# The second expert layer on tokens sorted by expert, with rows moved by indirect transfers

**Profiler page.** The page is one execution under the profiler, slowest core; times in us unless marked ns, Lnnn a source line. Parts: engine busy times, 40 slices in busy tenths (PEclk is TensorE's granted clock), DMA queues, the critical chain, the costliest instruction groups (busy, mean ns, idle before and its releaser), DMA issues.

```text
span 663.4 us, 9245 instructions
## 1 busy us (share of the span) xinstructions
PE 553.3 (83%) x3844; PEld 339.3 (51%) x3844; DVE 381.8 (58%) x594; ACT 263.4 (40%) x382; POOL 143.9 (22%) x106
## 2 busy tenths in 40 slices
PE   6788798896999998868874657868695999999994
PEld 3556577675555644433321223423564666767674
DVE  4863764535533518796989999997765144220111
ACT  2444643344412234323343314434244566442341
POOL 1112000001000022354464736465003000100000
PEclk9886965567799999997965878988787899999998
DMA  8910000000000000032000010000100000000000
GB/s 301 411 45 1 2 1 2 1 2 0 0 1 1 0 1 0 1 133 121 0 1 0 0 34 0 2 0 0 35 2 1 0 2 1 1 1 0 1 17 16
DMA packets 6233, 18.92 MB, mean 29 GB/s; under 512 B 688, under 2 KB 2352, under 8 KB 5680
## 3 DMA queue, kind: packets, MB, share of 16 engines
q1 hardware_dynamic: 6192, 18.34, 7.5%
HBM read 17.81 MB, written 0.52 MB: 28 GB/s over the span
## 4 chain that ended last, share of the span: by engine, by line
PE 61%; DVE 23%; issue 8%; ACT 4%; POOL 2%; DMA 1%; SPq 0%; DVEq 0%; ACTq 0%; POOLq 0%
PE banks L912 54%; PE banks L927 6%; DVE KM L841 6%; DVE KM L846 3%; ACT BIG L436 2%; DVE MX L621 2%; DVE KM L827 2%; DVE BIG L624 2%; POOL RS L358 1%; PE banks L918 1%; DVE ST L600 1%; DVE BIG L817 1%; POOL KM L406 1%; ACT X L454 1%; DVE BIG L791 1%
## 5 line engine op out<-in xcount | busy, mean ns | idle before, releaser
L406 POOL TENSOR_TENSOR KM<-V,BIG 128x1024 f32<-128x1024 f32 x32 | 89.0, 2783 | 96.0 <-ACT V L542 96.0
L358 POOL TENSOR_TENSOR RS<-VE,minus_half 128x4 f32<-128x4 f32 x16 | 20.4, 1274 | 368.1 <-DVE VE L610 368.0
L912 PEld LDWEIGHTS banks<-moe,BIG 128*128 128x128 f32 x768 | 90.2, 192 | 18.0 <-issue 10.7
L912 PE MATMUL banks<-moe,BIG 128*128 128x128 f32 x768 | 91.6, 276 | 2.7 <-DVE BIG L791 2.0
L912 PE MATMUL banks<-SPLITS,select_b 96*128 96x512 bf16 (+2 forms) x128 | 53.0, 429 | 41.3 <-DVE KM L846 23.6
L841 DVE TENSOR_TENSOR_SCAN KM<-KM 128x1024 f32<-128x1024 f32 x32 | 76.2, 2386 | 5.1 <-POOL KM L406 5.0
L912 PE MATMUL banks<-KM,second 128*128 128x512 f32 x128 | 75.3, 720 | 2.4 <-DVE KM L846 2.4
L436 ACT COPY BIG<-banks 128x1024 f32<-128x1024 f32 x36 | 36.3, 1012 | 74.0 <-PE banks L927 74.0
L912 PE MATMUL banks<-V,BIG 128*64 128x18 f32 (+2 forms) x1152 | 49.7, 229 | 17.8 <-ACT BIG L436 17.6
L621 DVE TENSOR_REDUCE MX<-banks 128x16 f32<-128x1024 f32 (+1 forms) x36 | 43.8, 1216 | 34.9 <-PE banks L912 34.9
L578 ACT ACTIVATE BIG<-banks 128x512 f32<-128x512 f32 x64 | 37.7, 600 | 63.9 <-PE banks L912 63.8
(11 more groups left out here) (153 smaller groups left out, 698.1 us busy)
## 6 DMA issues: line engine op xcount, KB each, us to landing
moe<-in_w_dram SPq DMA_DIRECT2D x8, 512.0 KB, 11.5
KM<-in_ctx_keys_dram SPq DMA_DIRECT2D x2, 1024.0 KB, 15.4
moe<-in_w2b_dram SPq DMA_DIRECT2D x4, 512.0 KB, 8.0
V<-in_ones_at_dram SPq DMA_DIRECT2D x2, 576.0 KB, 8.3
V<-in_ctx_values_dram SPq DMA_DIRECT2D x2, 576.0 KB, 15.5
mid<-in_mid_dram SPq DMA_DIRECT2D x1, 1128.0 KB, 9.4
V<-in_wide_values_dram SPq DMA_DIRECT2D x2, 544.0 KB, 4.1
moe<-in_w_dram SPq DMA_DIRECT2D x1, 1024.0 KB, 18.9
```

The lines of the kernel that those rows point to most:

```text
L358: nc.gpsimd.tensor_tensor(RS[s][:, :], VE[s][:, :], minus_half[:, :], ALU.pow).then_inc(sem["rstd_ready"][s], 1)
L406: nc.gpsimd.tensor_tensor(states(s, n), key_copies(s, n).unsqueeze(1).broadcast_to([P, 2, TOK]), XU[s], ALU.mult).then_inc(sem["drive_read ...
L912: return nc.tensor.matmul(out_, lhsT, rhs, start=start, stop=stop, skip_group_check=True)
```

**Timings so far.**

| | us |
|---|---|
| time, median of 3 runs | 671.86 (664.39 to 672.3) |
| time of the profiled execution | 665.15 |
| its span in the profile | 663.4 |
| TensorE matmuls busy | 553.3 (83%) |
| VectorE busy | 381.8 (58%) |
| ScalarE busy | 263.4 (40%) |
| GpSimd busy | 143.9 (22%) |
| mean granted TensorE clock | 0.867 |

**Task.**

```python
logits = xf @ gate_w + gate_b                                   # xf: 1024 x 128
one_hot = jax.nn.one_hot(jnp.argmax(logits, axis=-1), E)        # E = 8
h = jax.nn.gelu(jnp.einsum('td,edh->teh', xf, w1), approximate=True)   # w1: 8 x 128 x 512
y = jnp.einsum('teh,ehd->ted', h, w2)                           # w2: 8 x 512 x 128
out = jnp.einsum('te,ted->td', one_hot, y)
```

**Change tried.** The chosen expert of each token is turned into a place: matmuls with a strictly triangular matrix and with ones count the earlier tokens of the same expert, and VectorE adds 128 times the number of full or partly filled tiles of the experts before it. Every expert's tokens so begin at a multiple of 128, and 11 tiles hold 512 tokens of 8 experts in every case. GpSimd scatters the normalized rows of a stream to these places in a scratch array in HBM by four indirect transfers; three plain transfers bring the sorted rows back, and TensorE transposes them. For each of the 11 tiles a register that was loaded with the owner of the tile addresses the weights: one matmul of 128 tokens against 512 hidden columns, the gelu, four transposes of the result, a copy by VectorE, four matmuls down, and a copy by ScalarE. The results are stored to a second scratch array in three transfers, four indirect transfers gather them into token order, and VectorE adds the residual. The scratch for the sorted rows is cleared at the start. The strings of turns are new for all engines over the whole program, and some semaphores are merged. The core of the diff:

```diff
+LATE = 11
...
-def second_moe_order():
-    order = [("gain", 0, 0)]
-    for e in range(E):
-        order += [("up", e, 0), ("up", e, 1)]
-        if e + 1 < E:
-            order.append(("gain", e + 1, 0))
-        order += [("up", e, 2), ("up", e, 3)]
-    return order
...
-        def late_hidden(s, e, c):
-            return BIG[s][:, 2 * (e % 2) + c // 2, (c % 2) * TOK:(c % 2) * TOK + TOK]
-
         def gain0(s, e):
             return (QT, KT)[e % 2][s][:, :]
 
-        def gain1(s, e):
-            return KMF[s][:, e % 2, :]
+        def flat_keys(s):
+            return KM[s].rearrange("p a j t -> p (a j t)")
+
+        def sorted_x(s):
+            return flat_keys(s)[:, 0:LATE * P].rearrange("p (j d) -> p j d", d=P)
+
+        def sorted_y(s):
+            return flat_keys(s)[:, LATE * P:2 * LATE * P].rearrange("p (j d) -> p j d", d=P)
+
+        def flat_big(s):
+            return BIG[s][:, :, :].rearrange("p a b -> p (a b)")
+
+        def sorted_xt(s):
+            return flat_big(s)[:, 0:LATE * P]
+
+        def late_hidden(s, t):
+            return flat_big(s)[:, LATE * P + (t % 2) * 512:LATE * P + (t % 2) * 512 + 512]
+
+        def late_hidden_t(s, t):
+            return flat_big(s)[:, LATE * P + 1024 + (t % 2) * 512:LATE * P + 1024 + (t % 2) * 512 + 512]
+
+        late_bank = lambda t: (t + 3) % 4
+        late_x_rows = [nc.dram_tensor(f"late_x_rows{s}", (LATE * P, P), F32, kind="Internal").ap() for s in STREAMS]
+        late_y_rows = [nc.dram_tensor(f"late_y_rows{s}", (LATE * P, P), F32, kind="Internal").ap() for s in STREAMS]
+        groups = [slice(0, 4), slice(4, 8), slice(8, LATE)]
...
+                    for t in STREAMS:
+                        load(late_x_rows[t], a["zeros"], "cleared")
...
+                sp.wait_ge(sem["rows_moved"][s], 16 * TILES)
+                rows_in = late_x_rows[s].rearrange("(j p) d -> p j d", p=P)
+                for g in groups:
+                    sp.dma_start(sorted_x(s)[:, g, :], rows_in[:, g, :]).then_inc(sem["sorted_moved"][s], 16)
+                yield True
+                rows_out = late_y_rows[s].rearrange("(j p) d -> p j d", p=P)
+                for g in groups:
+                    sp.wait_ge(sem["sorted_ready"][s], g.stop)
+                    sp.dma_start(rows_out[:, g, :], sorted_y(s)[:, g, :]).then_inc(sem["sorted_moved"][s], 16)
+                    yield True
...
+                pool.wait_ge(sem["places_ready"][s], 1)
+                pool.wait_ge(sem["cleared"], 32)
+                for i in range(TILES):
+                    nc.gpsimd.indirect_dma_start(
+                        late_x_rows[s], bass.IndirectOffsetOnAxis(ap=PLACES[s][:, i:i + 1], axis=0), XB[s][:, i, :],
+                        None).then_inc(sem["rows_moved"][s], 16)
+                yield True
+                pool.wait_ge(sem["sorted_moved"][s], 16 * 2 * len(groups))
+                for i in range(TILES):
+                    nc.gpsimd.indirect_dma_start(
+                        OH[s][:, i, :], None, late_y_rows[s],
+                        bass.IndirectOffsetOnAxis(ap=PLACES[s][:, i:i + 1], axis=0)).then_inc(sem["rows_moved"][s], 16)
...
+                for k, g in enumerate(groups):
+                    act.wait_ge(sem["xT_psum"][s], 7 + k)
+                    nc.scalar.activation(sorted_xt(s)[:, g.start * P:g.stop * P], W[s][:, k, 0:(g.stop - g.start) * P],
+                                         ACT.Identity, bias=col("ln2_b"), scale=col("ln2_w")
+                                         ).then_inc(sem["xT_ready"][s], 1)
+                    yield True
+                for t in range(LATE + 2):
+                    if t < LATE:
+                        act.wait_ge(sem["moe_psum"][s], len(MOE0) + t + 1)
+                        if t >= 2:
+                            act.wait_ge(sem["probsT_psum"][s], 18 + t - 1)
+                        nc.scalar.activation(late_hidden(s, t), W[s][:, late_bank(t), :], ACT.Gelu_apprx_tanh
                                              ).then_inc(sem["act_ready"][s], 1)
+                        yield True
+                    if t >= 2:
+                        act.wait_ge(sem["down_psum"][s], E - 1 + t - 1)
+                        nc.scalar.copy(sorted_y(s)[:, t - 2, :], W[s][:, late_bank(t - 2), 0:P]
+                                       ).then_inc(sem["sorted_ready"][s], 1)
...
-                yield from best(0, 0, 1, 4, small(2))
-                previous()
-                nc.vector.tensor_copy(G3[s][:, :, 0:8], small(2)).then_inc(sem["gates_split"][s], 1)
-                yield True
-                for what in MOE1:
-                    kind, e, c = what
-                    if kind == "gain":
-                        dve.wait_ge(sem["moe_psum"][s], len(MOE0) + AT1[what] + 1)
-                        nc.vector.tensor_tensor(gain1(s, e), W[s][:, AT1[what] % 3, :], xt(s), ALU.mult).then_inc(sem["gain_ready"][s], 1)
-                        yield True
+                yield from best(0, 0, 1, 4, None)
+
+                start = START[s]
+                dve.wait_ge(sem["router_psum"][s], 3)
+                step(nc.vector.tensor_tensor(
+                    COUNT[s][:, :, :], W[s][:, 3, 96:96 + E].unsqueeze(2).broadcast_to([P, E, 4]),
+                    part(second, SECOND, "filled").unsqueeze(1).broadcast_to([P, E, 4]), ALU.is_gt))
+                yield True
+                previous()
+                step(nc.vector.tensor_reduce(start[:, 0, :], COUNT[s][:, :, :], AX.X, ALU.add))
+                yield True
+                previous()
+                step(nc.vector.tensor_tensor_scan(start[:, 1, :], part(second, SECOND, "ones")[:, 0:E], start[:, 0, :],
+                                                  0.0, ALU.mult, ALU.add))
+                yield True
+                previous()
+                step(nc.vector.tensor_tensor(start[:, 2, :], start[:, 1, :], start[:, 0, :], ALU.subtract))
+                yield True
+                previous()
+                step(nc.vector.scalar_tensor_tensor(
+                    out=PLACE[s][:, 0, :, :], in0=start[:, 2, :].unsqueeze(1).broadcast_to([P, TILES, E]),
+                    scalar=float(P), in1=W[s][:, 3, 64:64 + TILES * E].rearrange("p (i e) -> p i e", e=E),
+                    op0=ALU.mult, op1=ALU.add))
+                yield True
+                previous()
+                step(nc.vector.tensor_tensor(PLACE[s][:, 1, :, :], PLACE[s][:, 0, :, :], G3[s][:, :, 0:8], ALU.mult))
+                yield True
+                previous()
+                with nc.allow_low_precision(reason="a place is a whole number below 2048"):
+                    nc.vector.tensor_reduce(PLACES[s][:, :], PLACE[s][:, 1, :, :], AX.X, ALU.add
+                                            ).then_inc(sem["places_ready"][s], 1)
+                yield True
+                step(nc.vector.tensor_tensor(
+                    OWNER[s][:, 0, :, :], start[0:1, 1, :].unsqueeze(1).broadcast_to([1, 16, E]),
+                    part(second, SECOND, "order", 1).unsqueeze(2).broadcast_to([1, 16, E]), ALU.is_le))
+                yield True
+                previous()
+                step(nc.vector.tensor_reduce(OWNER[s][:, 1, :, 0], OWNER[s][:, 0, :, :], AX.X, ALU.add))
+                yield True
+                previous()
+                nc.vector.tensor_scalar(OWNERS[s][:, :], OWNER[s][:, 1, :, 0], E - 1.0, 512.0, ALU.min, ALU.mult
+                                        ).then_inc(sem["places_ready"][s], 1)
+                yield True
+                for t in range(LATE):
+                    dve.wait_ge(sem["probsT_psum"][s], 18 + t + 1)
+                    if t >= 2:
+                        dve.wait_ge(sem["down_psum"][s], E - 1 + t - 1)
+                    nc.vector.tensor_copy(late_hidden_t(s, t), W[s][:, late_bank(t), :]
+                                          ).then_inc(sem["hidden_ready"][s], 1)
+                    yield True
                 dve.wait_ge(sem["residual_biased"][s], 3)
-                yield from residual(5, 3, flat(X))
+                dve.wait_ge(sem["rows_moved"][s], 16 * 2 * TILES)
+                step(nc.vector.tensor_tensor(flat(R), flat(OH), flat(X), ALU.add))
...
-                yield from transpose_gates(1, 8)
-
-                def down1(e):
-                    pe.wait_ge(sem["act_ready"][s], 16 + 4 * e + 4)
-                    for i in range(TILES):
+                pe.wait_ge(sem["gates_split"][s], 2)
+                hot = G3[s][:, :, 0:8]
+                ranks = W[s][:, 3, 64:64 + TILES * E].rearrange("p (i e) -> p i e", e=E)
+                mm(ranks, earlier_b[:, :], hot, stop=False)
+                for i in range(TILES - 1):
+                    mm(ranks[:, i + 1:, :], ones_b[:, :], hot[:, i:i + 1, :].broadcast_to([P, TILES - 1 - i, E]),
+                       start=False, stop=False)
+                for i in range(TILES):
+                    j = mm(W[s][:, 3, 96:96 + E], ones_b[:, :], hot[:, i, :], start=False, stop=(i == TILES - 1))
```

(157 more changed lines are left out.)

42 lines of the change are left out of this document (10 added, 32 removed).

**After the run.** Change in run time: -4.6%.

| | before | after |
|---|---|---|
| time, median of 10 runs, us | 669.01 (664.39 to 673.92) | 641.61 (634.92 to 649.47) |
| span in the profile, us | 663.4 | 641.4 |
| mean granted TensorE clock | 0.867 | 0.822 |

The ratio is 0.954, with a 95% interval of 0.948 to 0.959: the kernel is 4.6% faster. The medians, 27 us apart, are over all runs, while the ratio leaves out the slow ones, over 1.5% above the fastest of the same kernel, of which the experiments' kernels had none. Where the changed kernel is compared with an experiment it therefore stands at about 638 us (0.954 x 669.0).

The account below looks back on a forecast made before the run. The prediction took TensorE to bound the last expert layer: 129.4 us removed less 54 us added spares about 75 us. Minus 34 us (moves 24, counting 4, clock 6), the gain is 41 us, giving 631 us, between 609 and 659 us.

Parts of the forecast that it names:

- the 129.4 us lie all on the path: Last expert layer, TensorE: the dense work removed for both streams, 129.4 us, was all taken to be on the path.
- the 75 us saved: TensorE: removing 129.4 us of dense work and adding 54 us for 22 sorted tiles spares about 75 us.
- The price of a tile: Sorted layer on TensorE: 0.98 us up, 0.53 us transposes, 0.94 us down; 2.45 us per tile, 54 us for 22.
- The moves: Scatter, load, store and gather in series, stream 1's with little to hide behind: about 6 us a phase, 24 us in all.
- Counting and places: Ahead of the sorted layer: counting, places and register loads together add about 4 us.
- The slower clock: TensorE: a slower clock after its idle time costs about 6 us.
- The rival: Fixed turns hold stream 1's attention behind stream 0's rows, phases take 18.9 us: about 683 us; slower by over 2%, 0.07.

**Why the prediction was right in direction and range, and too high in its gain.**

The time fell from 669.0 to 641.6 us (about 638 us by the ratio of 0.954); 631 us was forecast, in a range of 609 to 659 us.

- **The main cause.** Sorting replaces 129.4 us of TensorE work by 63.3 us, and that turns the end of the program from TensorE's throughput into stream 1's own chain: attention and router, scatter and load, 11 tiles, store and gather, norm. On that chain only stream 1's half of the experts counts in full. Two kernels show it: with stream 0's dense experts left out of the kernel before (61 us of TensorE work) the time fell by only 11 us, from 666.3 to 655.0 us; with stream 0's sorted experts (30 us of TensorE work) left out of the changed kernel it fell from about 638 to 633.1 us, close to the 631.8 us that the changed kernel reaches with all its work and only stream 0's last tiles in another place. Between the two kernels without stream 0's experts lie 21.9 us, so that most of the whole gain comes from stream 1's half (their orders of turns differ as well).

- **The step that failed: that the 129.4 us lie all on the path, so that the 75 us saved count in full.** The chain of waits before showed matmuls almost without a break, and the prediction took every one of them as time of the end. But TensorE was full because stream 0's dense work filled stream 1's attention and router: without that work they take 56.6 us, in which TensorE is busy for only 32.7 us, at a granted clock of 0.56; with it they took 70.5 us. Taking work away from such a stretch uncovers the chain under it. By stretches of stream 1's path (spans): the experts went from 71.5 to 34.9 us, a gain of 36.6 us; attention and router from 70.5 to 58.8 us, a gain of 11.7 us; places, scatter and load added 12.6 us, store and gather 8.9 us, and stream 1 started 4.8 us later. That makes 22 us, the difference of the spans: 48.3 us were saved on this path where 75 us were forecast, and 26.3 us given back where 34 us were. The 4.8 us need not come from the change, since the kernel before with stream 0's experts left out, the same up to that point, started there 2.4 us later too.

- **The price of a tile was nearly right.** Forecast were 2.45 us for up, down and the four transposes. Measured are (45.2 + 14.0)/22 = 2.69 us, part of them at a lower clock; at the full clock one tile follows another after 2.19 us (578.52 and 580.71 us in TensorE's timeline). The transposes of the sorted rows, 4.1 us, were not in the sum, so that the layer spares 66 us of TensorE and not 75.

- **The moves were sized fairly, and are not the missing gain.** Forecast were 24 us for the four phases. A kernel that moves no rows took 621.3 us, 17 us less than 638 us, and its trace puts the 17 us at the moves. Most of scatter and load is hidden behind stream 0's tiles: TensorE waited 2.9 us.

- **The small terms.** Counting and places (4 us forecast with the register loads) stand on the chain for 1.5 us, from 577.3 to 578.8 us. The slower clock (6 us forecast) was not priced by itself: outside the layer TensorE's busy time rose by about 12.6 us, and how much of that lies on the path is not shown.

- **A term that was missing: the fixed order in the tail.** Three of stream 0's tiles stand between stream 1's first ones. Stream 0's gather so lands at 614.2 us, VectorE waits for it in its fixed order, and stream 1's copies behind it leave TensorE idle. With these tiles put first the kernel took 631.8 us instead of 638 us (the intervals of the two ratios, 0.937 to 0.951 and 0.948 to 0.959, overlap a little; the spans differ by 7.1 us), and stream 1's experts 26.3 us instead of 34.9 us. This cost and that of the moves overlap: with the tiles first, the stall is gone and TensorE waits for no rows, so that of the moves little more than the 8.7 us that store and gather add at the end is left. That the kernel in this order comes out at the 631 us of the forecast is chance in part: the saving on the path was taken too high, and the transfers' cover too low.

- **The rival, stream 1's attention held up by stream 0's rows with dear transfers (683 us), did not happen.** A phase of four indirect transfers took 6.1 to 6.3 us, not 18.9 us, and the new order brings stream 0's rows in before TensorE turns to them, which it does at 558.4 us without a wait.

- **The new order of turns is no loss by itself.** It brings stream 0 to its router 25 us later. With the dense layer the new order costs 18 us (685.4 against 667.1 us): more of stream 0's dense work is left behind stream 1's router, and from there to the residual sum it takes 86.3 us instead of 71.5 us. With the sorted layer the old order is no better (645.4 against 638 us): stream 0's tiles then fill the attention, and stream 1's scatter and load stand bare for 7.3 us. So sorting is worth 47 us under the new order and 22 us under the old one, and the 27 to 31 us measured are not a price of either part alone.

What stays open: the profiles of the changed kernel and of the one without moves differ by 4.6 us ahead of stream 1's router, which the moves of stream 1 cannot cause. Differences of up to 6 us stand between traces of the same instructions in the first layer, and the medians show the 17 us alone, so that it is most likely a difference of the two executions.

**What to carry to other kernels.**

An engine that is busy without a break is not yet the bound of all its work: where two streams share it, ask how long the last stream's own chain takes with the other's work left out, and let a saving count only down to that chain. A kernel with one stream's work left out prices this in one run. When the work shrinks, the order in which two streams are interleaved has to be found again, since an engine in fixed order turns one stream's late transfer into the other's stall.

**What the runs showed of the hardware.**

- Four indirect transfers of 128 rows of 512 bytes are issued one after the other: each keeps GpSimd busy for 0.96 us, with 0.30 us between them, and lands in 2.2 to 3.0 us, so that a phase of four takes 6.1 us for the scatter and 6.3 us for the gather:

```profile
L451 POOL DMA_INDIRECT late_x_rows<-XB,PLACES x8: 958/959/1226, 539.7 to 583.0; - x8
L457 POOL DMA_INDIRECT OH<-late_y_rows,PLACES x8: 940/950/1011, 607.9 to 631.3; - x8
...
DMA to landing us min/median/max: 2.2/2.4/3.0
```

  These rows are from the view of the places' tile: minimum, median and maximum in ns, and the last line in us. The Trainium skill, page "DMA: Bandwidth & Descriptors", section "Anatomy of one DMA — SWDGE (gpsimd) path", fits one transfer issued by GpSimd as 2.0 us plus its bytes at 436 bytes per ns, which makes an estimate of 2.15 us for 64 KB; the 2.2 to 3.0 us of the trace agree at their lower end.

- Weights addressed by a register cost TensorE nothing that the trace shows: ten such matmul instructions (one tile's up and down) took 1.92 us at the full clock, and with fixed addresses matmuls of the same sizes came to 0.98 + 0.94 us as means over 500 to 664 us, most of it at a granted clock of 0.97 to 1.00:

```profile
580.71 1.92 PE L1013 MATMUL banks<-moe,BIG 128*128 x10
```

- Less work made TensorE slower per instruction: in stream 1's attention the 32 matmuls of a value step took 1.11 us before, at a granted clock of 0.97 for the stretch, and 1.90 us in three of four cases with the sorted layer, at 0.61 between 530.8 and 561.8 us, that is mostly at 1.2 instead of 2.4 GHz. TensorE was busy there for 21.1 of 31.0 us, and before for 70.3 of 70.5 us. Leaving stream 0's experts out of the kernel before did the same: 1.90 us, at 0.56 for the stretch.
